# Seven stages on one core: the next stage's loads and first norm issued from inside the stage in front

## The diff under test

Four stages (`causal_attention`, `rotary_front`, `full_attention`, `key_lookup`) get their constants and first inputs in tensors that are opened before the stage in front of them, at low addresses. The stage in front loads them: `expert_front` once the first sequence is stored, `causal_attention` likewise (and it also makes the first chunk's layernorm of the next stage), `rotary_front` the first keys, queries and values, with its GpSimd clearing those buffers in its first four chunks. `full_attention` loads the constants of `key_lookup` at its start and that stage's first chunk near its end. In `key_lookup` each engine waits only for the loads that it needs next, the product of keys and router moves behind the first chunk's projection, the gate is made inside the last chunk, and the output goes through four buffers in between the last lookups.

```diff
-    def clear(self):
+    def clear(self, ahead=None):
         self.nc.all_engine_barrier()
-        self.nc.clear_and_free_semaphores(self.sems)
+        self.nc.clear_and_free_semaphores(self.sems + (ahead.sems if ahead else []))
...
+def load_rotary_ahead(sp, a, p):
+    load_rotary_x(sp, a, p, 0)
+    sp.dma_start(p.ident[:], a["ident"]).then_inc(p.ident_in, 16)
+    for k in range(KD):
+        sp.dma_start(p.w_qk[:, k, :], a["w_qk"][k * 128:(k + 1) * 128, :]).then_inc(p.w_in, 16)
+    load_rotary_x(sp, a, p, 1)
+    for dst, src in ((p.b_qk[:], a["b_qk"]), (p.cos[:], a["cos"]), (p.sin[:], a["sin"]),
+                     (p.w_v[:, 0, :], a["w_v"][0:128, :]), (p.w_v[:, 1, :], a["w_v"][128:256, :]), (p.b_v[:], a["b_v"].broadcast_to([128, KVD]))):
+        sp.dma_start(dst, src).then_inc(p.table_in, 16)
...
+def load_rw(sp, a, p, u):
+    src = a["rwT"][u * NE:(u + 1) * NE, :].rearrange("(g h) t -> h g t", h=2)
+    for h in range(2):
+        sp.dma_start(p.rwB[h * HD:(h + 1) * HD, u % NRW, :, :], src[h:h + 1, :, :].broadcast_to([HD, KO, TILE])).then_inc(p.rw_in[u % NRW], 16)
+def load_causal_ahead(sp, a, p):
+    load_qk(sp, a, p, 0)
+    sp.dma_start(p.above[:], a["above"]).then_inc(p.above_in, 16)
+    sp.dma_start(p.ident[:], a["ident"]).then_inc(p.ident_in, 16)
+    load_v(sp, a, p, 0)
+    for u in range(NRW):
+        load_rw(sp, a, p, u)
+    sp.dma_start(p.w_o[:], a["w_o"].rearrange("(m p) n -> p m n", p=128)).then_inc(p.w_in, 16)
...
+                    if c == CPB + 1:
+                        sp.wait_ge(qk_out, 16 * c)
+                        sp.wait_ge(rw_out, 16 * (c + 1))
+                        for par in range(2):
+                            sp.wait_ge(v_out[par], 16 * ((c + 1 - par) // 2))
+                        load_causal_ahead(sp, a, following)
...
-                load_qk(0)
-                sp.dma_start(above[:], a["above"]).then_inc(above_in, 16)
-                sp.dma_start(ident[:], a["ident"]).then_inc(ident_in, 16)
-                load_v(0)
-                load_rw(0)
-                sp.dma_start(w_o[:], a["w_o"].rearrange("(m p) n -> p m n", p=128)).then_inc(w_in, 16)
-                load_rw(1)
                 load_x(0)
-                load_rw(2)
-                load_rw(3)
-                load_qk(1)
-                load_v(1)
+                load_qk(sp, a, p, 1)
+                load_v(sp, a, p, 1)
                 load_x(1)
                 for u in range(UNITS):
                     if u + NRW < UNITS:
-                        load_rw(u + NRW)
+                        sp.wait_ge(mix_ready, u + 1)
+                        load_rw(sp, a, p, u + NRW)
+                    if u == QT + 1:
+                        sp.wait_ge(x_out, 16 * QUARTERS)
+                        load_rotary_ahead(sp, a, following)
...
+            @block.gpsimd
+            def _(pool):
+                nc.gpsimd.memset(following.mhalf[:], -0.5).then_inc(following.half_set, 1)
+                pool.wait_ge(following.half_set, 1)
+                rotary_root(nc, pool, following, 0)
...
+                    if u == QT + 6:
+                        rotary_statistics(nc, dve, following, 0)
+                        rotary_variance(nc, dve, following, 0)
+                    if u == QT + 8:
+                        rotary_normalize(nc, dve, following, 0)
...
+def clear_attention_ahead(nc, pool, p, turn):
+    if turn == 0:
+        nc.gpsimd.memset(p.k_max[64:128, :, :].bitcast(FP32), 0.0).then_inc(p.kmax_clear, 1)
+        pool.wait_ge(p.kmax_clear, 1)
+        nc.gpsimd.memset(p.v[:], 0.0).then_inc(p.v_clear, 1)
+        pool.wait_ge(p.v_clear, 1)
+    elif turn == 1:
+        nc.gpsimd.memset(p.q[PEAK:128, :, :, :].bitcast(FP32), 0.0).then_inc(p.q_clear, 1)
+        pool.wait_ge(p.q_clear, 1)
+    elif turn == 2:
+        nc.gpsimd.memset(p.k_exp[64:128, :, :].bitcast(FP32), 0.0).then_inc(p.kexp_clear, 1)
+        pool.wait_ge(p.kexp_clear, 1)
+    else:
+        nc.gpsimd.memset(p.k_exp[PEAK:PEAK + PARTS, :, :], 1.0).then_inc(p.ones_set, 1)
+        pool.wait_ge(p.ones_set, 1)
+        nc.gpsimd.memset(p.v[:, :, :, HW:HW + 1], 1.0).then_inc(p.ones_set, 1)
+        pool.wait_ge(p.ones_set, 2)
+def load_attention_maxima(sp, a, p):
+    sp.wait_ge(p.q_clear, 1)
+    load_attn_q(sp, a, p, 0, 0, Q_ROWS)
+    sp.wait_ge(p.kmax_clear, 1)
+    load_attn_k(sp, a, 0, 0, p.k_max, K_MAX, HALF, HALF, p.kmax_in)
+def load_attention_rest(sp, a, p):
+    load_attn_k(sp, a, 0, 0, p.k_exp, K_LOW, 0, L, p.kexp_in)
+    sp.wait_ge(p.kexp_clear, 1)
+    load_attn_k(sp, a, 0, 0, p.k_exp, K_HIGH, 0, L, p.kexp_in)
+    sp.dma_start(p.ident[:], a["ident"]).then_inc(p.const_in, 16)
+    sp.wait_ge(p.v_clear, 1)
+    load_attn_v(sp, a, p, 0, 0)
+    load_attn_q(sp, a, p, 0, 1, Q_ROWS)
...
+                        load_rotary_x(sp, a, p, c + 2)
+                    if c == CPB + 1:
+                        for par in range(2):
+                            sp.wait_ge(v_out[par], 16 * CPB // 2)
+                            sp.wait_ge(parts_out[par], 16 * NOUT * CPB // 2)
+                        load_attention_maxima(sp, a, following)
+                    if c == CPB + 2:
+                        load_attention_rest(sp, a, following)
...
+                    if c < CPB:
+                        pool.wait_ge(q_ready, (c + 1) * NPC)
+                        clear_attention_ahead(nc, pool, following, c)
...
-                statistics(0)
-                variance(0)
-                normalize(0)
...
+def load_lookup_x(sp, a, p, c):
+    ctx_view, x2_view = (a[n].rearrange("(n p) d -> p n d", p=128) for n in ("ctx", "x2"))
+    sp.dma_start(p.ctx[:], ctx_view[:, ds(c * TPC, TPC), :]).then_inc(p.c_in, 16)
+    sp.dma_start(p.x2[:], x2_view[:, ds(c * TPC, TPC), :]).then_inc(p.c_in, 16)
+def load_lookup_ahead(sp, a, p):
+    two = lambda n: a[n].rearrange("(k p) n -> p k n", p=128)
+    for dst, src in ((p.ident[:], a["ident"]), (p.w_o[:], two("w_ho")), (p.b_o[:], a["b_ho"].broadcast_to([128, D]))):
+        sp.dma_start(dst, src).then_inc(p.o_in, 16)
+    sp.wait_ge(p.w_r_clear, 1)
+    for row in (0, HIGH):
+        sp.dma_start(p.w_r[:, row:row + RD], a["w_r"]).then_inc(p.q_in, 16)
+    for dst, src in ((p.keysT[:], a["keysT"]), (p.rk[RD:RD + 1, :], a["reliability"][:, 0:CH]), (p.rk[HIGH + RD:HIGH + RD + 1, :], a["reliability"][:, CH:NK]),
+                     (p.w_q[:], two("w_fq"))):
+        sp.dma_start(dst, src).then_inc(p.q_in, 16)
+    for dst, src in ((p.w_u1[:], two("w_u1")), (p.b_u1[:], a["b_u1"]), (p.w_u2[:], a["w_u2"]),
+                     (p.scalars[:, 0:1], a["unc_b2"].broadcast_to([128, 1])), (p.scalars[:, 1:2], a["gate_w1"].broadcast_to([128, 1])),
+                     (p.scalars[:, 2:3], a["gate_bias"].broadcast_to([128, 1])), (p.values[:], two("values"))):
+        sp.dma_start(dst, src).then_inc(p.rest_in, 16)
...
+                load_lookup_ahead(sp, a, following)
...
+                        if last and qc == 1:
+                            sp.wait_ge(ctx_out, 16 * (u - 1))
+                            load_lookup_x(sp, a, following, 0)
...
-                nc.gpsimd.memset(k_max[64:128, :, :].bitcast(FP32), 0.0).then_inc(kmax_clear, 1)
-                pool.wait_ge(kmax_clear, 1)
-                nc.gpsimd.memset(q[PEAK:128, :, :, :].bitcast(FP32), 0.0).then_inc(q_clear, 1)
-                pool.wait_ge(q_clear, 1)
-                nc.gpsimd.memset(v[:], 0.0).then_inc(v_clear, 1)
-                pool.wait_ge(v_clear, 1)
-                pool.wait_ge(kexp_clear, 1)
-                nc.gpsimd.memset(k_exp[PEAK:PEAK + PARTS, :, :], 1.0).then_inc(ones_set, 1)
-                pool.wait_ge(ones_set, 1)
-                nc.gpsimd.memset(v[:, :, :, HW:HW + 1], 1.0).then_inc(ones_set, 1)
-                pool.wait_ge(ones_set, 2)
+                nc.gpsimd.memset(following.w_r[:], 0.0).then_inc(following.w_r_clear, 1)
...
-                nc.vector.memset(k_exp[64:128, :, :].bitcast(FP32), 0.0).then_inc(kexp_clear, 1)
...
-        result = s.sb("result", [128, 2, TPC, D])
+        result = s.sb("result", [128, 4, TPC, D])
...
-                with sp.Fori(0, NCH) as c:
+                with sp.Fori(1, NCH) as c:
                     sp.wait_ge(x3_ready, c * TPC)
-                    sp.dma_start(ctx[:], ctx_view[:, ds(c * TPC, TPC), :]).then_inc(c_in, 16)
-                    sp.dma_start(x2[:], x2_view[:, ds(c * TPC, TPC), :]).then_inc(c_in, 16)
-                with sp.Fori(0, NCH // 2) as pair:
-                    for par in range(2):
-                        c = pair * 2 + par
-                        sp.wait_ge(out_ready, (c + 1) * TPC)
-                        sp.dma_start(out_view[:, ds(c * TPC, TPC), :], result[:, par, :, :]).then_inc(out_done[par], 16)
-                for par in range(2):
-                    sp.wait_ge(out_done[par], 16 * (NCH // 2))
+                    load_lookup_x(sp, a, p, c)
+                for c in range(NCH):
+                    sp.wait_ge(out_ready, (c + 1) * TPC)
```

(193 more changed lines are left out.)

263 lines of the change are left out of this document (91 added, 172 removed).

## The program it belongs to

```python
x = x + _L0_attn_ref(_layernorm(x), ...)   # stages mamba_front, selective_scan: a state-space scan
x = x + _L0_ffn_ref(_layernorm(x), ...)    # expert_front: 16 experts weight q, k, v; causal_attention
x = x + _L1_attn_ref(_layernorm(x), ...)   # rotary_front: q, k, v with rotary; full_attention (16 heads of 16, 4 key heads)
x = x + _L1_ffn_ref(_layernorm(x), ...)    # key_lookup

def _L1_ffn_ref(h, ...):                   # key_lookup, after x3 = x2 + ctx @ Wo + bo
    scores = rq @ rk.T / sqrt(48) + reliability            # 1024 keys
    top_scores, top_idx = top_k(scores, 8)
    log_var = log1p(var(h))
    normalized_var = log_var / (log_var.mean() + 1e-6)     # mean over all 2048 tokens of every sequence
    learned = gelu(h @ unc_w1.T + unc_b1) @ unc_w2.T + unc_b2
    gate = sigmoid(gate_w1 * clip(0.5 * normalized_var + 2.5 * sigmoid(learned), 0, 5) + gate_bias)
    return h + gate[..., None] * (softmax(top_scores) @ values[top_idx])
```

## The kernel as it stood

| | |
|---|---|
| time, median of 3 runs | 3662.48 us (3660.83 to 3666.27) |
| the profiled execution | 3666.12 us; its span 3664.1 us |
| busy in the span: PE, DVE, ACT, POOL | 3253.3 us (89%), 2754.8 (75%), 2232.4 (61%), 964.0 (26%) |
| mean granted TensorE clock | 0.955 of full speed |
| first instruction queued by SyncE in causal_attention, rotary_front, full_attention, key_lookup | 1360.22, 1675.82, 1815.28, 3286.17 us |

### Profiler output for the unedited kernel

The page is one execution under the profiler, slowest core; times in us unless marked ns, Lnnn a source line. Parts: engine busy times, 40 slices in busy tenths (PEclk is TensorE's granted clock), DMA queues, the critical chain, the costliest instruction groups (busy, mean ns, idle before and its releaser), DMA issues. The chain is left out here.

```text
span 3664.1 us, 55043 instructions
## 1 busy us (share of the span) xinstructions
PE 3253.3 (89%) x18162; PEld 1625.8 (44%) x18162; DVE 2754.8 (75%) x4130; ACT 2232.4 (61%) x3970; POOL 964.0 (26%) x906
## 2 busy tenths in 40 slices
PE   7848888898899988997789999999999999977896
PEld 3316777776566646774312222222222222214664
DVE  6639999998566653445798888888888888835665
ACT  5659999998100001222258888888888888862442
POOL 7529999997000000002300000000000000001000
PEclk9979999999899998999879999999999999998998
DMA  4448443310311127223300000000000010011001
GB/s 132 166 139 186 124 107 93 104 58 24 107 54 45 44 44 179 70 64 102 103 14 14 21 14 21 14 21 14 21 14 21 16 24 14 9 30 46 23 23 46
DMA packets 218534, 216.74 MB, mean 59 GB/s; under 512 B 63954, under 2 KB 164434, under 8 KB 217492
## 3 DMA queue, kind: packets, MB, share of 16 engines
q1 hardware_dynamic: 218276, 213.41, 21.1%
HBM read 145.99 MB, written 67.37 MB: 58 GB/s over the span
## 5 line engine op out<-in xcount | busy, mean ns | idle before, releaser
L1787 DVE TENSOR_REDUCE attn_part_max<-attn_pM 128x1 f32<-128x1024 f32 x1024 | 1204.9, 1219 | 162.1 <-PE attn_pM L1842 159.0
L1767 ACT ACTIVATE attn_probs<-attn_pE 128x512 f32<-128x512 f32 x2048 | 1089.7, 597 | 205.7 <-PE attn_pE L1891 201.2
L1891 PE MATMUL attn_pE<-attn_q,attn_k_exp 128*128 128x512 bf16 x2048 | 629.0, 385 | 31.3 <-ACT attn_q L1739 24.7
L535 POOL TENSOR_TENSOR scan_dbu<-scan_du,scan_b_all 128x2048 f32<-128x2048 f32 x128 | 578.4, 4553 | 14.9 <-DVE scan_h L594 12.9
L1862 PE MATMUL attn_pA<-attn_probs,attn_v 128*32 128x512 f32 x4096 | 560.3, 604 | 0.0
L594 DVE TENSOR_TENSOR_SCAN scan_h<-scan_abar,scan_states,scan_dbu 128x512 f32<-128x512 f32 x384 | 458.6, 1301 | 0.0
L1891 PEld LDWEIGHTS attn_pE<-attn_q,attn_k_exp 128*128 128x128 bf16 x2048 | 139.1, 97 | 608.7 <-ACT attn_probs L1767 464.6
L608 PE MATMUL scan_hT<-scan_ident,scan_h 128*128 128x128 f32 x2048 | 324.1, 282 | 71.7 <-ACT scan_hcT L546 29.5
L559 ACT ACTIVATE scan_abar<-scan_delta,scan_decay 128x512 f32<-128x512 f32 x512 | 366.8, 717 | 17.3 <-DVE scan_h L594 17.3
L1720 POOL TENSOR_TENSOR attn_peak_parts<-attn_peak,attn_zero 128x4 bf16<-128x4 f32 x128 | 26.6, 208 | 1277.0 <-DVE attn_peak L1791 1277.0
L546 ACT ACTIVATE scan_hcT<-scan_hT,scan_c_t 128x512 f32<-128x512 f32 x512 | 361.7, 707 | 1.1 <-PE scan_hT L608 1.1
(11 more groups left out here) (274 smaller groups left out, 3642.8 us busy)
## 6 DMA issues: line engine op xcount, KB each, us to landing
scan_b_all<-mid_BC SPq DMA_DIRECT2D x32, 1024.0 KB, 10.0
causal_rwB<-mid_rwT SPq DMA_DIRECT2D x64, 256.0 KB, 4.2
attn_q<-mid_q_parts SPq DMA_DIRECT2D x224, 64.0 KB, 2.4
mid_gT<-front_gT SPq DMA_DIRECT2D x8, 1024.0 KB, 7.6
mid_uT<-front_uT SPq DMA_DIRECT2D x8, 1024.0 KB, 9.2
mid_dT<-front_dT SPq DMA_DIRECT2D x8, 1024.0 KB, 4.3
scan_delta<-mid_dT SPq DMA_DIRECT2D x8, 1024.0 KB, 8.0
scan_u_in<-mid_uT SPq DMA_DIRECT2D x8, 1024.0 KB, 10.2
```

Source lines behind the costliest of these rows:

```text
L535: nc.gpsimd.tensor_tensor(dbu[:, G % NDBU, :, :], du[:, u % 2, :, :], b_row, ALU.mult).then_inc(dbu_ready, 1)
L1767: nc.scalar.activation(probs[:, kt % 4, h, :], pE[:, bank(item), :], ACT.Exp, scale=SCALE).then_inc(exp_done, 1)
L1787: nc.vector.reduce_max(part_max[:, h, j, i:i + 1], pM[:, m % 2, :], AXIS_X).then_inc(max_read, 1)
L1891: nc.tensor.matmul(pE[:, bank(item), :], k_exp[:, par, kt * 128:(kt + 1) * 128], q[:, qc, h, :], start=True, stop=True).then_inc(e_psum, 1)
```

## On the chip

New time over old: 0.9824, so faster.

The changed kernel takes 3599.4 us (median of four runs, 3594.3 to 3601.1) against 3662.5 us before: the ratio is 0.9824 with a 95% interval of 0.9807 to 0.9841, so 63 us or 1.8% less. The forecast was 3598 us.

What follows compares the result with a forecast made beforehand. Bound at each changed place by a stage entry, TensorE idle while early-issuable loads land; 16 (lookup) + 9 (rotary) + 9 (full attention) + 23 (causal) + 11 (end) - 3 = 65 us saved, so 3598 us, 8 in 10 between 3582 and 3616.

Steps and rivals of the forecast that it cites:

- The entry of the lookup, forecast 16 us: Start of key_lookup: 12.7 us of load wait go and the key product (about 4 us) moves behind the first projection; 16 us saved.
- Rotary and full attention, forecast 9 us each: Entries of rotary_front (13.83 us less 4.7) and full_attention (18.16 us less 4.7 and 4 of draining): 9 us saved each.
- the 4.7 us of store and barrier: Idle time read at key_lookup's entry, 3281.44 to 3286.17, claimed to remain as last store and barrier; about 4.7 us.
- a guess of 4 us of draining: At full_attention's entry, 4 us of the 18.16 us guessed to be the rotary stage's last chunk draining.
- Causal attention, forecast 23 us: Fifth tile's weights, 58 us after opening: 7 of 13 MB remain queued, so 33 us plus slack; 23 us saved.
- The end, forecast 11 us: End of key_lookup: most output moves into VectorE's waits, less the gate's table loads ahead of the last softmaxes; 11 us saved.
- The main term: End of key_lookup: last output chunk comes 22.7 us after the last scaling; most of the output moves into VectorE's waits.
- The price: End of key_lookup: the gate's function-table loads now stand ahead of the last softmaxes, lowering the saving counted to 11 us.
- Three us given back to the stages in front: The first norm and the buffer clears run in the stages in front and cost 3 us there.
- the strongest way to the other side: Early loads in one queue delay running stages, GpSimd's clears hold up VectorE in rotary: about 3672 us; slower 0.02.
- The forecast total of 65 us: Whole kernel: 16 + 9 + 9 + 23 + 11 - 3 = 65 us saved, giving 3598 us.

## Looking back

### Why the prediction was right

**What the 63 us are.** The time went from 3662.5 to 3599.4 us because four stages no longer start with a wait for their loads and the last one no longer makes its output behind everything else. TensorE's first instruction in the four stages came 9.1 to 12.7 us after the opening before and comes 0.1 to 0.4 us after it now. Taken back one at a time, the parts cost: the loads of causal attention 24 us, the entries of rotary and full attention together 14 us, the new end of the lookup 13 us. The lookup's entry was not undone as a whole; by the traces it is worth 12.4 to 16.0 us. These add to 63 to 67 us.

**The entry of the lookup, forecast 16 us.** The forecast took 12.7 us for the wait for the loads, and some 3 us more for the product of keys and router, which moves behind the first chunk's projection. The first chunk's learned term (the input of the gate, by which the progress of the stage can be read) now comes 45.9 to 49.5 us after the stage's opening instead of 61.9. This part is not all due to loading early: with the loads back at the stage's own start, but in order of need, it came at 55.5 us and the kernel took 3607.1 us.

**Rotary and full attention, forecast 9 us each.** The forecast took the idle time in front of the first TensorE instruction less the 4.7 us of store and barrier, and for full attention less a guess of 4 us of draining. Rotary went from 139.5 to 130.6 us, full attention from 1470.9 to 1463.1. The guess was good: 8.7 us of idle time are left there. The first TensorE instruction of full attention now comes 0.4 instead of 9.9 us after the opening. Of these 9.5 us the stage keeps 7.8: its first output is stored 95.2 instead of 104.5 us after the opening, and one later unit takes 48.9 us instead of 47.4.

**Causal attention, forecast 23 us.** It became 25.4 us, and with its loads put back alone the stage took 316.5 us instead of 290.2. The forecast counted the bytes in the queue up to the fifth tile, whose weights had come 58 us after the opening, and expected the smaller queue to be the limit still, at 33 us and more. That step was wrong: the tile starts 31.6 us after the opening and waits for TensorE, not for a load. That the number came close all the same is in part luck. The gain has two halves that the forecast did not part: with the loads at the stage's own start but the second sequence's moved behind the weights of the first tiles, the stage took 304.0 us, so 12.5 us are the order of one queue and 13.8 us the loading ahead.

**The end, forecast 11 us.** With the gate and the output put back behind the last lookup, the kernel took 3614.7 us, 13 us more. The main term was right: the output ended 22.7 us behind the last scaling and now ends 1.7 us behind it. The price was put on the wrong thing. The forecast feared the function-table loads ahead of the last softmaxes. They cost little: the exponential starts 1.5 us after the instruction that it waits for, where it started 0.1 us after it. What costs more is that 16 output pieces, 6.4 us, stand ahead of a scaling for which TensorE waits 4.08 us instead of 1.23, to run slower after it (5.38 and 6.70 us in two profiles for what took 3.72): the last scaling comes 28.9 us after the last chunk's learned term, against 23.6 before.

**Three us given back to the stages in front.** This did not happen. Without the first norm inside it causal attention took the same 290.2 us, and without GpSimd's clears rotary took the same 130.4 us from its first TensorE instruction to its end. The part of the expert stage in which the next stage's loads run shows why; the windows of 1200 to 1360 us, before and then changed (stretch, length, busy time and instructions of PE, PEld, DVE, ACT and POOL, granted clock, DMA share, GB/s):

```profile
1200.00:1360.00 160.00, 154.50 (x552) 97.42 (x550) 104.30 (x365) 10.23 (x30) 4.03 (x4) 0.99 0.09 28
```

```profile
1200.00:1360.00 160.00, 154.28 (x550) 97.22 (x550) 104.23 (x365) 10.21 (x30) 4.04 (x5) 1.00 0.29 64
```

The DMA share (last but one) goes from 0.09 to 0.29 and TensorE's busy time stays (154.3 of 160 us): the stage is bound by TensorE, and the loads did not hold it up. So the strongest way to the other side, early loads that hold back the running stage and clears that hold up VectorE, found no ground.

**The sum.** The forecast total of 65 us and the measured 63 agree because no term was off by more than 5 us and the misses went both ways. Causal attention gave 25.4 us for 23, the end 13 to 16 for 11, and the 3 us were not given back; against this the lookup's entry gave 12.4 in one of two profiles for 16, full attention 7.8 for 9, and the lookup's body, which the forecast had not counted, grew. That these cancel within 2 us is luck. Between its first and last learned term the body takes 266.8 to 267.9 us against 264.6 before. For the same number of matmuls TensorE is busy there 244.1 to 245.2 us instead of 240.7, at a granted clock of 0.94 instead of 0.96. What lowered the clock there was not tried.

### What to carry to other kernels

Where stages are parted by a barrier, the idle time from a stage's opening to its first useful instruction can be read from one row. In three of the four stages here it was about what loading ahead gave (9.1 us of idle time for 8.9, 9.9 for 7.8, 12.7 for 12.4 to 16.0); in causal attention, where the order of the queue also held up a later tile, the gain was 25 us for an entry of 10. Loads put into a stage that TensorE bounds were free here. Before loads are moved ahead, put the queue into the order in which they are needed: here that alone would have given half of the largest part. Work moved into an engine's waits should not stand in its program ahead of something for which the bounding engine waits.

### What the runs showed of the hardware

A cast on VectorE was held up by a clear on GpSimd. In the kernel before, and again with full attention's entry back, whose timeline follows, the cast ends with the clear beside it:

```profile
1799.02 3.51 POOL L1846 MEMSET attn_k_exp<- 3x4096 bf16 x1
1799.05 3.56 DVE L1945 CAST attn_ident_bf<-attn_ident 128x128 bf16<-128x128 f32 x1 [3.36 <-DMA attn_ident<-in_ident]
```

In the changed kernel the same cast takes 0.24 us. The Trainium skill's page "SBUF — State Buffer", section "Who interferes with whom", says that a cast can take the port pair shared with GpSimd, and that the one that comes second blocks for the whole instruction; the pair of rows agrees.

The lookup stage differs by 6 us between two executions of one kernel, and the granted clock with it: 348.5 us at 0.91 with TensorE busy for 295.2 us, 354.5 us at 0.89 with TensorE busy for 300.1 us. Shorter idle time at its entry did not bring the higher clock. After 5.1 us of idle time the first eight matmuls with the output weights took 3.78 us, at a granted clock of 0.50 (3247.20 to 3256.00), the level of 1.2 GHz. In the kernel before, after the wait of 17.5 us and the key product, they took 1.97 us, at 0.99 (3303.00 to 3312.00). Why the higher level came in the one case and not in the other was not tried.

A switch of ScalarE's function table cost 1.28 us in the last chunk. The load before an exponential started at 3562.06 and the exponential at 3563.35, 0.01 us after the load's end; the sigmoid in front of the load had ended at 3562.04. The Trainium skill's page "ScalarE: Activation LUTs", section "What ACT_TABLE_LOAD costs", has the same 1.28 us for the load and a drain of 1.38 us beside it; no such drain shows at this switch.
